# Batch 0's norm, router, routing and weights moved from the first feed-forward layer into the last attention unit

## The edit

The buffers of the preparation get a place of 24 KiB per partition beside the feed-forward weights. Two of the three `q_ops`/`k_ops` buffers and `v_raw` of attention lie in the same place; the units that use them are over when the preparation begins. The preparation's functions are the former ones with the semaphore prefix as an argument, so batches 1 to 3 still use them in the stream. For batch 0 they run with the prefix `p_` in attention's step loop:

```diff
-            ALONE_BANKS = OUT
+            ALONE_BANKS = OUT - 1
+            READY = OUT - 1
+            LAST_ROWS = max(k for k in range(ALL_STEPS) if asked_for(k))
+            NORMED, ROWS_TURNED, LOGITS, WEIGHTS_TURNED = LAST_ROWS + 1, (ALONE + 1, ALONE + 2), ALONE + 4, ALONE + 13
 ...
 VectorE, in the loop over the steps k
+                        if k == LAST_ROWS:
+                            dve.wait_ge(S["a_v_ops"], UNITS)
+                            dve.wait_ge(S["a_scores"], bank_use((UNITS - 2) * STEPS, 0) + 1)
+                            dve.wait_ge(S["a_added"], 2 * GROUPS)
+                            normed = ready_norm(dve, ready_chain, S, "p_", 0, 0)
+                            for _ in range(3):
+                                next(normed)
+                        if k == NORMED:
+                            all_of(normed)
+                        for c in range(2):
+                            if k == ROWS_TURNED[c]:
+                                dve.wait_ge(S["p_xT"], c + 1)
+                                dve.tensor_scalar(hT[:, c * BANK:(c + 1) * BANK], ps[:, READY, :], mod_cols[:, 0, 0, 4:5],
+                                                  mod_cols[:, 0, 0, 3:4], ALU.mult, ALU.add).then_inc(S["p_hT"], 1)
+                        if k == LOGITS:
+                            dve.wait_ge(S["p_scores"], 1)
+                            ready_chain.link(dve.tensor_scalar(scores[:], scores[:], 1.0, None, ALU.add))
+                            ready_chain.link(dve.reciprocal(scores[:], scores[:]))
+                            routed = ready_routes(dve, ready_chain, S, "p_", 0)
+                        if k > LOGITS:
+                            for _ in range(4):
+                                next(routed, None)
+                    all_of(routed)
                     invert(2 * UNITS - 1, LAST_OUT)
+                    dve.wait_ge(S["p_zero"], 1)
+                    all_of(ready_weights(dve, ready_chain, S, "p_", 0, c_parts0, READY))
 ...
 ScalarE, after the exponentials of step k
+                        if k == LAST_ROWS:
+                            act.wait_ge(S["p_var"], 1)
+                            act.activation(ln[:, 1, :], ln[:, 0, :], ACT.Sqrt).then_inc(S["p_std"], 1)
+                        if k == LOGITS:
+                            act.wait_ge(S["p_logits"], 1)
+                            act.activation(scores[:].rearrange("p n e -> p (n e)"), ps[:, READY, 0:NT * E0], ACT.Exp, scale=-1.0) \
+                                .then_inc(S["p_scores"], 1)
 ...
 GpSimd, in step k
+                        if k == ALONE + 1:
+                            pool.wait_ge(S["a_scores"], bank_use(ALONE, 0) + 1)
+                            pool.memset(c_parts0[:], 0.0).then_inc(S["p_zero"], 1)
+                        for c in range(2):
+                            if k == ROWS_TURNED[c] + 1:
+                                cols = slice(c * BANK, (c + 1) * BANK)
+                                pool.wait_ge(S["p_hT"], c + 1)
+                                pool.tensor_copy(h_parts[0][:, cols], hT[:, cols]).then_inc(S["p_h_high"], 1)
+                                pool.wait_ge(S["p_h_high"], c + 1)
+                                minus_high(pool, h_parts[1][:, cols], hT[:, cols], h_parts[0][:, cols]).then_inc(S["p_h_low"], 1)
 ...
 TensorE
+                    def turn_weights(c):
+                        if c == 0:
+                            pe.wait_ge(S["p_combine"], 1)
+                        else:
+                            pe.wait_ge(S["p_c_rest"], 1)
+                        for n in range(4):
+                            last = pe.transpose(ps[0:E0, READY, n * P:(n + 1) * P], combine[:, 4 * c + n, :], ident[:])
+                        last.then_inc(S["p_cT"], 1)
 ...
                         if k > 1:
                             values(k - 2)
+                        for c in range(2):
+                            if k == ROWS_TURNED[c]:
+                                if c:
+                                    pe.wait_ge(S["p_hT"], 1)
+                                pe.wait_ge(S["p_xn"], 4 * (c + 1))
+                                for n in range(4):
+                                    last = pe.transpose(ps[:, READY, n * P:(n + 1) * P], xn[:, 4 * c + n, :], ident[:])
+                                last.then_inc(S["p_xT"], 1)
+                        if k == LOGITS - 1:
+                            pe.wait_ge(S["p_hT"], 2)
+                            for n in range(NT):
+                                last = pe.matmul(ps[:, READY, n * E0:(n + 1) * E0], hT[:, n * P:(n + 1) * P], router[:],
+                                                 start=True, stop=True)
+                            last.then_inc(S["p_logits"], 1)
+                        if k == WEIGHTS_TURNED:
+                            turn_weights(0)
                     values(ALL_STEPS - 2)
                     values(ALL_STEPS - 1)
                     turn_out(LAST_OUT, 2 * UNITS - 1)
+                    turn_weights(1)
             S.end()
 ...
 the feed-forward phase: what stood ahead of its stream
-                    for use in FIRST_USES:
-                        use_bank7(use)
 ...
-                    deviation(0)
-                    for c in range(2):
-                        turned_rows(0, c)
-                    router_scores(0)
-                    for c in range(2):
-                        rows_high(0, c)
 ...
-                    for w in c_parts:
-                        pool.memset(w[:], 0.0).then_inc(S["f_zero"], 1)
-                    pool.wait_ge(S["f_zero"], 2)
-                    for c in range(2):
-                        rows_low(0, c)
+                    pool.memset(c_parts[1][:], 0.0).then_inc(S["f_zero"], 1)
 ...
-                    all_of(norm(0))
-                    all_of(routes(0))
-                    all_of(cut_combine(0))
```

More of the change, by code:

```diff
@@ L234, in adaln_program @@
         W_COLS = 2 * ALL + FT * P
-        ffn_own.enter_context(nc.sbuf_tensor("ffn_place", [P, 2 * W_COLS], F32, side="right"))
+        READY_BYTES = 24 * 1024
+        ffn_own.enter_context(nc.sbuf_tensor("ffn_place", [P, 2 * W_COLS + READY_BYTES // 4], F32, side="right"))
         W_AT = MEMORY_END - 4 * 2 * W_COLS
+        READY_AT = W_AT - READY_BYTES
         HIGH_AT = W_AT + 4 * W_COLS
@@ L264, in adaln_program, with ready @@
         outs_dram = nc.dram_tensor("choice_outs", [K * TOKENS + SLOTS, P], F32, kind="Internal").ap()
+        EG = 4
+        NG = E0 // EG
+        TOP_GROUPS, TOP = 2, 4
+        assert FEATS % P == 0
+        place = READY_AT
+        def ready(name, shp, dt=F32):
+            nonlocal place
+            size = int(np.prod(shp[1:])) * (2 if dt == BF16 else 4)
+            place += size
+            assert place <= W_AT
+            return at(name, shp, dt, place - size)
+        h_parts = [ready(f"h_parts{i}", [P, T], F32R) for i in range(2)]
@@ new lines, in adaln_program @@
+        ahead, tied = [ready(n, [P, 2 * E0 * E0]) for n in ("ahead", "tied")]
+        scores, biased, rank, chosen, masked, combine = [ready(n, [P, NT, E0]) for n in ("scores", "biased", "rank", "chosen", "masked", "combine")]
+        pair_max, pair_sum = [ready(n, [P, NT * NG, 2]) for n in ("pair_max", "pair_sum")]
+        top_a, top_b = [ready(n, [P, NT * NG]) for n in ("top_a", "top_b")]
+        group_score = ready("group_score", [P, NT, NG])
+        total, inverse = [ready(n, [P, NT]) for n in ("total", "inverse")]
@@ new lines, in adaln_program, with ready_norm @@
+        LATE_AT = READY_AT + 16 * 1024
+        assert place <= LATE_AT
+        place = LATE_AT
+        c_rest = ready("c_rest", [E0, T])
+        c_mid = ready("c_mid", [E0, T], BF16)
+        c_parts0 = ready("c_parts0", [3 * 32, T], BF16)
+        def ready_norm(dve, ch, S, pre, b, done):
+            tt, link = dve.tensor_tensor, ch.link
+            for n in range(NT):
+                ch.did(dve.bn_stats(stats[:, n, :], x_all[:, b * NT + n, :]))
+                if n % 4 == 3:
+                    yield
+            ch.wait()
+            for n in range(NT):
+                ch.did(dve.bn_aggr(mv[:, n, :], stats[:, n, :]))
+            ch.wait()
+            step = [ln[:, i, :] for i in range(7)]
+            dve.tensor_scalar(step[0], mv[:, :, 1], EPS, None, ALU.add).then_inc(S[pre + "var"], 1)
+            yield
+            yield
+            dve.wait_ge(S[pre + "std"], done + 1)
+            link(dve.reciprocal(step[2], step[1]))
+            link(tt(step[3], step[2], step[2], ALU.mult))
+            link(tt(step[4], step[3], step[0], ALU.mult))
+            link(dve.tensor_scalar(step[5], step[4], -0.5, 1.5, ALU.mult, ALU.add))
+            link(tt(step[6], step[5], step[2], ALU.mult))
+            if done:
+                dve.wait_ge(S[pre + "xT"], 2 * done)
+            for n in range(NT):
+                if n % 2 == 0:
+                    yield
```

(164 more changed lines are left out.)

36 lines of the change are left out of this document (22 added, 14 removed).

## What the kernel has to compute

```python
h = _layernorm(x, axis=-1) * (1 + ca) + sa
x = x + ga * attention(h)                       # 16 heads of width 8, softmax
h = _layernorm(x, axis=-1) * (1 + cb) + sb
x = x + gb * ffn(h)
...
# ffn: mixture of experts, E=16 experts in G=4 groups, inner width 176, plus a shared expert
scores = sigmoid(h @ gate_w.T)
sfc = scores + gate_bias
# the sum of the best 2 of each group of 4 ranks the groups: keep 2 groups, then the best 4 experts
combine_w = scores of the chosen 4 / (their sum + 1e-20)
act = silu(h @ gate_proj) * (h @ up_proj)
y = einsum('tei,ehi,te->th', act, down_proj, combine_w) + shared expert
```

## Baseline

| what | value |
|---|---|
| median of 3 runs | 1700.92 us |
| the profiled execution: its time, its span | 1705.24 us, 1703.4 us |
| TensorE matmul busy | 1351.7 us (79%) |
| VectorE busy | 1281.8 us (75%) |
| ScalarE busy | 954.9 us (56%) |
| GpSimd busy | 605.3 us (36%) |

### Its profile

One profiled execution on the slowest core, in us unless ns is written; L12 is line 12 of the kernel. 1 busy time (PEld: TensorE's weight loads), 2 busy tenths in 40 slices (PEclk: granted clock), 3 DMA queues, 4 the chain that ended last, 5 costly groups with the idle time before them and its releaser, 6 DMA issues. The chain is left out here.

```text
span 1703.4 us, 21476 instructions
## 1 busy us (share of the span) xinstructions
PE 1351.7 (79%) x7398; PEld 759.1 (45%) x7398; DVE 1281.8 (75%) x2048; ACT 954.9 (56%) x1780; POOL 605.3 (36%) x628
## 2 busy tenths in 40 slices
PE   5798888888888888888299999999999556107980
PEld 4122222222222222221188889888998446105760
DVE  5887888788878888860679879789655698716974
ACT  2157878788777888878165565555555111204652
POOL 4432002400231003331146556556666012472662
PEclk8569999999999999999599999999999777558995
DMA  3110211021112212000000000000000300014115
GB/s 108 51 36 28 75 46 46 9 83 44 47 43 83 58 58 58 20 2 1 0 1 1 1 1 1 1 1 1 1 1 1 103 9 20 30 54 124 41 43 153
DMA packets 65711, 63.02 MB, mean 37 GB/s; under 512 B 8578, under 2 KB 57186, under 8 KB 65218
## 3 DMA queue, kind: packets, MB, share of 16 engines
q1 hardware_dynamic: 60177, 51.74, 10.6%
q0 software_dynamic: 4096, 8.92, 1.5%
q10 hardware_dynamic: 1329, 0.98, 0.2%
HBM read 35.01 MB, written 26.21 MB: 36 GB/s over the span
## 5 line engine op out<-in xcount | busy, mean ns | idle before, releaser
L388 DVE TENSOR_REDUCE row_max<-psum 128x1 f32<-128x1024 f32 x512 | 603.0, 1219 | 109.3 <-PE psum L381 97.8
L648 ACT ACTIVATE prob<-psum 128x512 f32<-128x512 f32 x1024 | 532.3, 608 | 148.0 <-PE psum L964 147.6
L381 PE MATMUL psum<-k_ops,q_ops 48*128 48x512 bf16 x1024 | 350.7, 405 | 13.6 <-DVE row_max L388 10.2
L964 PE MATMUL psum<-q_ops,k_ops 51*128 51x512 bf16 x1024 | 304.8, 387 | 48.7 <-ACT prob L648 32.9
L121 POOL TENSOR_TENSOR act_low<-acts,act_high 128x512 fp32r<-128x512 f32 (+1 forms) x200 | 261.0, 1305 | 221.8 <-ACT act_high L1239 221.6
L995 PE MATMUL psum<-prob,v_ops 128*32 128x512 f32 x2048 | 275.3, 609 | 24.3 <-ACT oT L612 23.3
L964 PEld LDWEIGHTS psum<-q_ops,k_ops 51*128 51x128 bf16 x1024 | 74.3, 94 | 373.4 <-ACT prob L648 271.2
L1233 ACT ACTIVATE gated<-psum 128x512 f32<-128x512 f32 (+1 forms) x200 | 119.5, 598 | 193.6 <-PE psum L117 192.3
L1405 DVE TENSOR_TENSOR prod<-gated,psum 128x512 f32<-128x512 f32 x176 | 120.7, 686 | 74.5 <-PE psum L117 51.0
L1239 ACT ACTIVATE act_high<-acts 128x512 fp32r<-128x512 f32 (+1 forms) x200 | 125.0, 625 | 33.5 <-DVE acts L1408 33.0
L1408 DVE TENSOR_TENSOR acts<-prod,psum 128x512 f32<-128x512 f32 x176 | 120.9, 687 | 6.1
(11 more groups left out here) (335 smaller groups left out, 2228.4 us busy)
## 6 DMA issues: line engine op xcount, KB each, us to landing
slots<-zeros SPq DMA_DIRECT2D x8, 576.0 KB, 5.0
slots_raw<-slots SPq DMA_DIRECT2D x8, 576.0 KB, 7.8
choice_outs<-zeros SPq DMA_DIRECT2D x8, 512.0 KB, 7.4
expert_raw<-in_w_dram SPq DMA_DIRECT2D x16, 256.0 KB, 5.5
got<-choice_outs SPq DMA_DIRECT2D x8, 512.0 KB, 7.2
k_ops<-k_parts SPq DMA_DIRECT2D x31, 96.0 KB
q_ops<-q_parts SPq DMA_DIRECT2D x31, 96.0 KB
q_parts<-partq SPq DMA_DIRECT2D x18, 128.0 KB
```

The lines of the kernel that those rows point to most:

```text
L381: last = pe.matmul(wide_bank(m)[:, c, :], q_ops[u % BUFFERS][rows, p, n * P:(n + 1) * P], k_ops[u % BUFFERS][rows, p, c * BANK:(c + 1) * B ...
L388: dve.tensor_reduce(rows[:, column(i):column(i) + 1], wide_bank(m).rearrange("p a n -> p (a n)"), axis=AX, op=ALU.max).then_inc(S["a_freed ...
L648: act.activation(prob[k % PROBS][:, h, :], ps[:, score_bank(use), :], ACT.Exp).then_inc(S["a_exp"], 1)
L964: pe.matmul(ps[:, score_bank(use), :], k_ops[u % BUFFERS][rows, p, n * P:(n + 1) * P], q_ops[u % BUFFERS][rows, p, c * BANK:(c + 1) * BANK ...
```

## On the chip

The kernel now needs 0.88% less time.

The changed kernel takes 1686.80 us, the median of five runs (1679.23 to 1689.09), against 1700.87 us before (five runs, 1698.88 to 1701.47): a ratio of 0.9912, 95% interval 0.9887 to 0.9937. It is faster by 14.1 us, and its runs lie 9.9 us apart where those of before lie 2.6 us apart. The profiled execution took 1684.23 us with a span of 1682.3 us. Busy time hardly moved: PE 1353.3 us after, 1351.7 us before; DVE 1280.4 and 1281.8 us; ACT 952.7 and 954.9 us. The work is the same, and only its place is another.

A forecast was written before the change was run, and what follows sets the result against it. VectorE's chain was taken to set the 43.6 us between attention's last reciprocal and the stream's first product. About 30 us go, about 9 come back and 21 stay, giving 1680 us, range 1671 to 1689.

The forecast's parts named there:

- the terms that attention gives back: Inside attention: TensorE's transposes and router products, ScalarE's root at step 234 and a late ranking; together about 9 us.
- What stays at the end: Behind attention's last reciprocal: cutting weights 6.4 us, barrier 2.3, first tile's six products about 4.5; some 13 of 43.6 us.
- TensorE's own new products in attention: In attention: transposes and router products, 1.88 + 4.04 us at half clock, about 3 at full, and four more transposes.
- The handover of the root: Step 234: ScalarE waits about 3 us for statistics and loads tables twice, 1.28 us each; 4 to 5 us on the path.
- A late end of the ranking: Step 253: the ranking, 22 us with its turn, fits almost exactly from step 244; ending late halts TensorE, 1 us.
- The sum: Whole change: about 30 us go from the end, about 9 come back in attention, 21 stay.
- The strongest way to the other side: Step 253: TensorE stands for the whole ranking, 22 us more come back, about 1702 us; slower by over 0.2%: chance 0.03.

## Afterwards

### Why the prediction came near, and which terms were off

The prediction was 1680 us with a range of 1671 to 1689 us; 1686.80 us was measured. Its mechanism is borne out: a preparation that hides behind the last attention unit. Of the terms that attention gives back, two were mis-sized: what ScalarE's square root sets off, and TensorE's wait for the combine weights.

The main cause of the gain is that batch 0's preparation, its ranking above all, now runs on VectorE while the last attention unit keeps TensorE and ScalarE busy: from attention's last reciprocal to the feed-forward stream's first product it is 10.55 us, 43.58 us before. With the ranking alone put back behind attention, and the turn (transpose) of its weights with it, this end was 31.06 us long, and the kernel took 1705.94 us, no faster than before (ratio 1.0014, interval 0.9999 to 1.0028). So the 20.5 us that the ranking and its turn take there are the gain, and the rest of the move about pays for what it disturbs.

What stays at the end (cutting the weights, the barrier, the first tile's products) had been put at 13 us; it is 10.55. Cutting the weights took 5.9 us (6.4 predicted), from there to the next phase's first instruction 1.2 us (2.3, which held an addition on GpSimd that now runs beside the cutting), and the first tile's products 3.5 us (4.5).

TensorE's own new products in attention had been put at 3 us. With the weights turned behind attention's last value products, only the transposes and the router's products are left in the way, and step 242 to the last reciprocal took 37.96 us, 2.5 to 4.1 us over the two traces of before. Two other kernels without a wait for the weights there lay 1.0 to 2.6 us over them (the ranking put back behind attention) and 3.9 to 5.6 us (that late turn together with the root on VectorE). So the term is of the right size, but not measured more closely than that.

The handover of the root, the norm's square root, to ScalarE at step 234 had been put at 4 to 5 us. It was 4.7 to 4.9 us in the four traces that have it, but the step missed what the wait sets off. TensorE stands for 3.86 us, and behind it its granted clock was 0.50. In one execution it was back at 1.00 about 4 us behind the wait; in another it stayed at 0.50 for over 20 us, with TensorE busy for 4.4 to 5.0 of each 5 us, and that cost 6.43 us more up to step 242, of which 2.5 us came back behind it. With the root computed on VectorE the wait, the low clock behind it and this cost were gone, and the kernel took 1677.60 us, 10.1 us less than the changed kernel beside it (1687.73 us). The Trainium skill, "TensorE: Matmul & The Clock Gate", Part 1, has the clock at either half or full rate, 1.2 or 2.4 GHz; the 0.50 and 1.00 of the windows agree. The two table loads inside the root's handover took 1.28 us each, the time that one took before. The Trainium skill, "ScalarE: Activation LUTs", section "What ACT_TABLE_LOAD costs", adds about 1.4 us of drain to each such load; in this trace the load at 753.51 us starts 0.01 us behind the last exponential and the next exponential 0.01 us behind the second load, so that nothing of it is seen, and the measurement decides.

A late end of the ranking, which halts TensorE at the turn of the weights at step 253, had been priced at 1 us. The ranking did end too late for it: TensorE stood for 3.15 us, and the granted clock was 0.50 in the 5 us behind it. Moved behind attention's last value products, the same turn made the stretch 4.97 us shorter, with the clock at 1.00 there; against the changed kernel's second trace, 2.44 us. With the root on VectorE, where the wait was 1.73 us, the move brought 1.54 us.

The sum had been 30 us saved, 9 us given back, 21 us net. Measured, against a trace of before each: 33.0 us saved and 12.3 given back, 20.7 us net, in one execution; 33.2 saved and 17.9 given back, 15.4 us net, in the other. That the first net agrees with the 21 us is luck in part: 3 us more were saved and 3 us more given back.

Behind the first product the prediction assumed no difference, and there was one. The traced executions lie 21.0 and 9.7 us apart in whole. In the first pair the stream was 4.2 us shorter with the change (462.9 against 467.0 us); in the second it was 0.9 us longer (466.9 against 466.0 us). The second layer's first stretch took 221.9 and 219.6 us in the changed kernel and 216.5 and 215.1 us before, at a mean granted clock of 0.63 against 0.66, so it gave back 5.5 and 4.5 us. That the change causes this is not shown: the kernel with the root on VectorE and the later turn, which has the change too, took 216.2 us. It and the trace of before with 215.1 us ran on another chip than the four kernels with the change that took 219.4 to 219.6 us, which leaves the chip as a rival. How the 14.1 us between the medians are made up is therefore known only for these two pairs of executions.

The strongest way to the other side, TensorE standing for the whole ranking, did not come about: it stood 3.15 us at step 253, while the ranking's chain on VectorE was 20.8 us long.

### What to carry to other kernels

A serial preparation at a phase's border can be hidden in an earlier stage if its long chain runs on an engine that is idle there, but each handover to the engines that are busy there is a place where they stop. Price such a stop by the wait and by the clock that TensorE has behind it, and put a handover where the busy engine waits anyway, or keep the small step on the idle engine: here the root on the idle engine was worth 10.1 us in the median, and the turn some steps later 4.4 us, or 1.5 us in the traces once the root was gone.

### What the runs showed of the hardware

After one and the same wait of 3.9 us TensorE's clock was back at full speed about 4 us behind the wait's end in two traces (the first of the changed kernel, and that with the weights turned behind the last value products), and stayed at 0.50 for over 20 us in two others (the second of the changed kernel, and that with the ranking behind attention), although TensorE was busy for 4.4 to 5.0 of each 5 us. Which of the two an execution takes was not found.

The spread of the runs may come from this in part, but that is not shown: only two of the changed kernel's eleven executions were traced. These eleven lie 10.6 us apart, the four with the root on VectorE 2.8 us. But with the late turn added to that the runs lie 7.1 us apart, and the kernel before, which has no such wait, spread over 6.4 us in 17 runs and over 9.2 us in 7 on another chip. So the root is not the only source of it.
